# Spreading bias rows by products with ones, and softmax sums on TensorE in two of three attention layers

### What does this kernel compute?

```
# layer 1 (code: layer 0): 16 heads, keys and values from [context, x] (256 keys), 0/1 mask per key
x = out_mlp(rmsnorm(softmax(mask(q @ k.T / 16)) @ v @ out_w + out_b + x)) + x
# layer 2 (code: layer 1): 32 query heads on 8 key heads, 128 context keys, additive mask
x = layernorm(softmax(q @ k.T / sqrt(8) + mask) @ v @ Wo + bo + x) * gamma + beta
# layer 3 (code: layer 2): recurrent time mixing over 128 tokens, 32 heads of 8, then channel mixing
x = x + (groupnorm(scan(k, v, w, r)) * silu(g)) @ Wo.T
x = x + sigmoid(xr2 @ fWr.T) * (relu(xk2 @ fWk.T)**2 @ fWv.T)
# layer 4 (code: layer 3): 16 heads, 128 keys from layernorm(context), mask per key
x = x + tanh(gate) * softmax(mask(Q @ K.T / 4)) @ V @ Wo.T
```

### What was edited?

- Bias rows: the four loads that repeat rows for 128 partitions become one load of all seven rows into one partition. Four products with a row of ones (`cast1` to `cast4`) spread them over the partitions in PSUM, and ACT or DVE copies them out. The first mask is done likewise (`flags0`, `cast0`, `bias0`).
- Layers 2 and 4 (code: 1 and 3): a step `less` on POOL (14 of 16 jobs in layer 2, 5 of 8 in layer 4) or DVE subtracts the maximum for the four heads at once. `exps` is then one activation of 128x512 without bias or sum. The sums come from PE: beside each product with the values, one with a block of ones goes to the other half of the stream's bank. `inv` takes the reciprocal of that half (128x256) after the last `weigh`; `ew` and `sum` are gone in these layers.
- All four lists are new. In layer 2, DVE has 3 of the `copy` steps (11 before) and ACT the others; in layer 3, more of the mixing additions are on DVE and fewer on POOL. The steps that prepare keys and values of layer 4 (`aT`, `k3`, `v3`) stand later in PE's list, behind the recurrence. The ends of two lists are shown after the cut diff.

```diff
 BANKS = 6
+SUMMED_ON_PE = (1, 3,)
...
 NO_PLACE = ("weigh", "gather", "plus", "warm", "fill")
-LAST_READER = dict(turn="copy", g2="gate", scores="mask")
+LAST_READER = dict(turn="copy", g2="gate", scores="mask", cast0="bias0")
...
         nT, x1T, EW, attnT = cm("nT"), cm("x1T"), tm("EW"), cm("attnT")
-        mlpT = per_stream("mlpT", [MT, P])
+        mlp_t = sb("mlpT", [PAIR, MT, P])
+        mlpT = [mlp_t[:, b] for b in range(PAIR)]
+        row_in = mlp_t.rearrange("p b k t -> p (b k t)")[:, 0:len(ROWS) * C]
+        ones_row, flags = H[0][:, 0:P], HN[0].rearrange("p (b s) -> p b s", b=PAIR)
...
         S, E, ET = sb("S", [RING_S, 512]), sb("E", [RING_E, 512]), sb("ET", [RING_T, 4, P])
+        ones_w = {1: sb("ones_w1", [24 + 8 + 24]), 3: sb("ones_w3", [16 + 16 + 16])}
...
         own_bank = [st.enter_context(nc.psum_tensor(f"own{b}", [P, 512], F32)) for b in range(PAIR)]
+        psS = [t[:, C:2 * C].rearrange("p (k t) -> p k t", k=CT) for t in own_bank]
         landed = {n: sem(n + "_landed") for n in (
-            "hA", "hB", "xA", "xB", "c", "m0", "m1", "m3", "s0", "cols", "row_v0", "row_v1", "row_o0", "row_b2", "rows",
+            "hA", "hB", "xA", "xB", "c", "m0", "m1", "m3", "s0", "cols", "rows",
...
+        def cast_span(name):
+            lo = (int(name[4:]) - 1) * 2 * C
+            return lo, min(lo + 2 * C, len(ROWS) * C)
+        def cast_rows(name):
+            lo, hi = cast_span(name)
+            return rowt.rearrange("p r c -> p (r c)")[:, lo:hi]
...
-            def load_row(name, lo, hi, width_=C):
-                load(name, rowt[:, lo:hi, 0:width_], rows[:, lo:hi, 0:width_].partition_broadcast(P))
...
             load("in32", const_t[:, 0:n32], consts[:, 0:n32])
-            load("m0", m0i[:, :, :], m0.partition_broadcast(P))
+            load("m0", m0i[0:1, :, :], m0.partition_broadcast(1))
+            load("rows", row_in[0:1, :], rows.rearrange("o r c -> o (r c)"))
             load_weights("v0", W0t, wl0, *at0["v"])
-            load_row("row_v0", 0, 1)
             load_weights("l1kv", W1t, wl1, at1["k"][0], at1["v"][1])
-            load_row("row_v1", 1, 2, 64)
             load("xA", X_in[:, 0, :], x[:, 0, :])
-            load_row("row_o0", 2, 3)
             load_weights("w1", W0t, wl0, *at0["w1"])
-            load_row("row_b2", 3, 4)
             load("m1", mb1[:, :, :], m1)
-            load_row("rows", 4, 7)
...
                 opens = weighs(layer, b)[0] == ("weigh", layer, b, n)
+                if layer in SUMMED_ON_PE:
+                    pe.wait_ge(*end("zeros"))
...
                                         ET[:, slot(RING_T, (layer, b, n)), s, :], start=opens, stop=False, skip_group_check=True)
+                    for s in range(4):
+                        ins = pe.matmul(psS[b][32 * s:32 * s + 32, ct, :], ones_w[1][:, 24 - 8 * kept:56 - 8 * kept],
+                                        ET[:, slot(RING_T, (layer, b, n)), s, :], start=False, stop=False,
+                                        skip_group_check=True)
...
                                         e, start=(opens and s == 0), stop=False, skip_group_check=True)
+                    for c in range(4) if layer in SUMMED_ON_PE else ():
+                        ins = pe.matmul(psS[b][32 * c:32 * c + 32, s, :], ones_w[3][:, 16 - 16 * second:48 - 16 * second],
+                                        ET[:, slot(RING_T, (layer, b, n - 1 + c // 2)), s * 2 + c % 2, :], start=False,
+                                        stop=False, skip_group_check=True)
...
                     finish(ins)
+                elif name == "cast0":
+                    pe.wait_ge(*end("flags0"))
+                    bank_free(("cast0",))
+                    finish(pe.matmul(whole("cast0")[:, 0:PAIR * P], ones_row[0:1, :],
+                                     flags[0:1, :, :].rearrange("p b s -> p (b s)"), start=True, stop=True))
+                elif name[0:4] == "cast":
+                    pe.wait_ge(*loaded("rows"))
+                    pe.wait_ge(*end("flags0"))
+                    bank_free((name,))
+                    lo, hi = cast_span(name)
+                    finish(pe.matmul(whole(name)[:, 0:hi - lo], ones_row[0:1, :], row_in[0:1, lo:hi], start=True, stop=True))
...
                 job = (layer, b, n)
-                act.wait_ge(*end("mask", *job))
+                act.wait_ge(*end("less" if layer in SUMMED_ON_PE else "mask", *job))
                 exp_place_free(job)
+                if layer in SUMMED_ON_PE:
+                    finish(act.activation(E[:, slot(RING_E, job), :], S[:, slot(RING_S, job), :], ACT.Exp, scale=-1.0))
+                    return
...
                     finish(act.activation(copies[name][b], half(name, b), ACT.Copy))
+                elif name[0:4] == "cast":
+                    act.wait_ge(*made(name))
+                    lo, hi = cast_span(name)
+                    finish(act.activation(cast_rows(name), whole(name)[:, 0:hi - lo], ACT.Copy))
...
+        def less(engine, layer, b, n):
+            engine.wait_ge(*end("mask", layer, b, n))
+            s = S[:, slot(RING_S, (layer, b, n)), :].rearrange("p (h s) -> p h s", h=4)
+            m = nmax[:, slot(RING_S, (layer, b, n)), :].unsqueeze(2).to_broadcast([P, 4, P])
+            engine.tensor_tensor(s, s, m, ALU.subtract).then_inc(done[ENGINE_OF["less", layer, b, n]], 1)
...
                     finish(ins)
+                elif name == "flags0":
+                    dve.memset(ones_row[0:1, :], 1.0)
+                    dve.wait_ge(*loaded("m0"))
+                    finish(dve.tensor_scalar(flags[0:1, :, :], m0i[0:1, :, :], 0.0, None, ALU.is_equal))
                 elif name == "bias0":
-                    dve.wait_ge(*loaded("m0"))
                     dve.memset(mb0[:, :, P:2 * P], 0.0)
-                    finish(dve.tensor_scalar(mb0[:, :, 0:P], m0i[:, :, :], 0.0, -BIG, ALU.is_equal, ALU.mult))
+                    dve.wait_ge(*made("cast0"))
+                    finish(dve.tensor_scalar(mb0[:, :, 0:P], half("cast0"), -BIG, None, ALU.mult))
+                elif name[0:4] == "cast":
+                    dve.wait_ge(*made(name))
+                    lo, hi = cast_span(name)
+                    finish(dve.tensor_copy(cast_rows(name), whole(name)[:, 0:hi - lo]))
...
                 elif name == "v0":
-                    dve.wait_ge(*loaded("row_v0"))
+                    dve.wait_ge(*end("cast1"))
                 elif name == "v1":
-                    dve.wait_ge(*loaded("row_v1"))
+                    dve.wait_ge(*end("cast1"))
...
                     layer = int(name[3])
+                    if layer in SUMMED_ON_PE:
+                        dve.wait_ge(*all_weighed(layer, b))
+                        finish(dve.reciprocal(sumT[b], psS[b][:, :, :]))
+                        continue
...
                     layer = int(name[4])
-                    dve.wait_ge(*end(f"sum{layer}", b))
-                    dve.wait_ge(*all_weighed(layer, b))
+                    if layer in SUMMED_ON_PE:
+                        dve.wait_ge(*end(f"inv{layer}", b))
+                    else:
+                        dve.wait_ge(*end(f"sum{layer}", b))
+                        dve.wait_ge(*all_weighed(layer, b))
...
                     dve.wait_ge(*end("norm1", b))
-                    dve.wait_ge(*loaded("rows"))
+                    dve.wait_ge(*end("cast3"))
...
                         pool.memset(t, 0.0)
+                    for layer, (at, d) in {1: (24, 8), 3: (16, 16)}.items():
+                        if layer in SUMMED_ON_PE:
+                            pool.memset(ones_w[layer][:, 0:at], 0.0)
+                            pool.memset(ones_w[layer][:, at:at + d], 1.0)
+                            pool.memset(ones_w[layer][:, at + d:], 0.0)
```

The last lines of DVE's and PE's lists:

```diff
 DVE_ORDER
-mask3.A1 mask3.A0 fv.B x4.B mask3.A3 x4T.B mask3.A2 q3.B copy3.A1 mask3.B1 mask3.B2 inv3.A mask3.B0 copy3.A2 copy3.A3
-copy3.A0 mask3.B3 ew3.A copy3.B0 inv3.B ew3.B copy3.B2 attn3.A attn3.B o3.A o3.B
+x4.A xcT.B shift0.B xk2.B q3.B square.B mask3.A0 mask3.A1 fv.B x4.B less3.A1 k3.B mask3.A2 mask3.A3 copy3.A1 mask3.B0
+mask3.B1 mask3.B3 mask3.B2 less3.B3 less3.B2 v3.B copy3.B1 inv3.A attn3.A inv3.B attn3.B o3.A o3.B
 PE_ORDER
-fv.B fill9 x4T.B turn3.A1 q3.B scores3.B0 turn3.A2 fill0 turn3.A3 turn3.A0 turn3.B1 weigh3.A3 weigh3.A1 turn3.B2
-sum3.A turn3.B0 turn3.B3 sum3.B weigh3.B1 weigh3.B3 o3.A o3.B
+k3.B x4T.B q3.B turn3.A0 turn3.A1 scores3.B0 v3.B turn3.A2 turn3.A3 weigh3.A1 weigh3.A3 turn3.B0 turn3.B1 turn3.B3
+turn3.B2 weigh3.B1 weigh3.B3 o3.A o3.B
```

More of the change, by code:

```diff
@@ L78 @@
 PE_ORDER = """
[L79 to L88, removed]
@@ L89 @@
-yT.B ynT.A fill1 g2.B o2.A ynT.B xcT.A fill5 o2.B fk.A fr.A fv.A fill8 xcT.B fill4 x4T.A q3.A fk.B scores3.A0 fr.B
-fv.B fill9 x4T.B turn3.A1 q3.B scores3.B0 turn3.A2 fill0 turn3.A3 turn3.A0 turn3.B1 weigh3.A3 weigh3.A1 turn3.B2
-sum3.A turn3.B0 turn3.B3 sum3.B weigh3.B1 weigh3.B3 o3.A o3.B
```

(57 more changed lines are left out.)

### What does the profiler show before the change?

One profiled execution on the slowest core, in us unless ns is written; L12 is line 12 of the kernel. 1 busy time (PEld: TensorE's weight loads), 2 busy tenths in 40 slices (PEclk: granted clock), 3 DMA queues, 4 the chain that ended last, 5 costly groups with the idle time before them and its releaser, 6 DMA issues.

```text
span 162.7 us, 3752 instructions; the slowest of 8 cores (159.5 to 162.7 us)
## 1 busy us (share of the span) xinstructions
PE 140.4 (86%) x1184; PEld 106.0 (65%) x1184; DVE 119.9 (74%) x473; ACT 91.8 (56%) x357; POOL 36.8 (23%) x66
## 2 busy tenths in 40 slices
PE   8865999999899998888699989998998588977783
PEld 3634667798679765464476877997765365855562
DVE  4263999997231579999975769999997885596962
ACT  0149399876404899999966262050205404298970
POOL 0402112305345010001403443606303404000000
PEclk9999999999999999999969999999999999999999
DMA  5578999999400000000000000000000000000001
GB/s 121 144 149 170 226 313 290 236 313 325 158 5 4 0 2 2 4 0 6 2 0 0 4 2 0 4 0 0 2 0 4 0 0 0 4 0 2 0 4 64
DMA packets 5635, 10.41 MB, mean 64 GB/s; under 512 B 1424, under 2 KB 4080, under 8 KB 4976
## 3 DMA queue, kind: packets, MB, share of 16 engines
q1 hardware_dynamic: 5616, 10.18, 22.9%
HBM read 9.91 MB, written 0.26 MB: 63 GB/s over the span
## 4 chain that ended last, share of the span: by engine, by line
PE 31%; DVE 17%; ACT 6%; issue 5%; DVEq 0%
PE ring L465 7%; DVE S L987 5%; ACT E L825 4%; PE ring L678 3%; PE own L472 3%; PE ring L507 3%; PE own L688 2%; PE own L626 2%; DVE ET L1007 2%; PE own L519 1%; PE ring L701 1%; PE ring L472 1%; PE own L707 1%; DVE N L1151 1%; PE own L694 1%
## 5 line engine op out<-in xcount | busy, mean ns | idle before, releaser
L825 ACT ACTIVATE E<-S,nmax 128x128 f32<-128x128 f32 (+1 forms) x128 | 52.8, 415 | 3.4 <-DVE nmax L987 2.7
L987 DVE CUSTOM_DVE_ANT_0 S<-ring,mb 128x128 f32<-128x128 f32 (+1 forms) x128 | 33.0, 319 | 10.4 <-issue 7.5
L507 PE MATMUL ring<-const_t,E 128*128 128x128 f32 x160 | 24.2, 281 | 4.1 <-DVE nmax L987 2.5
L507 PEld LDWEIGHTS ring<-const_t,E 128*128 128x128 f32 x160 | 18.1, 142 | 10.5 <-ACT E L825 6.4
L825 ACT ACTIVATION_READ_ACCUMULATOR E<-S,nmax 128x1 f32 x128 | 24.0, 188 | 0.0
L1007 DVE COPY ET<-ring 128x512 f32<-128x512 f32 x27 | 17.9, 684 | 2.4 <-PE ring L507 2.1
L1325 POOL TENSOR_TENSOR rs<-veps,minus_half 128x1 f32<-128x1 f32 x10 | 5.8, 579 | 35.5 <-DVE veps L1119 30.5
L465 PE MATMUL ring<-nT,w_l 128*128 128x128 f32 x80 | 10.4, 279 | 1.5 <-issue 0.7
L465 PEld LDWEIGHTS ring<-nT,w_l 128*128 128x128 f32 x80 | 9.5, 192 | 2.5 <-issue 1.1
L1178 DVE TENSOR_TENSOR_SCAN early<-wP,early 128x516 f32<-128x516 f32 x8 | 10.6, 1334 | 0.4
L987 DVE DVE_READ_ACCUMULATOR2_ANT nmax<- 128x1 f32 x128 | 10.6, 83 | 0.0
(11 more groups left out here) (188 smaller groups left out, 257.5 us busy)
## 6 DMA issues: line engine op xcount, KB each, us to landing
w_l<-in_wl SPq DMA_DIRECT2D x5, 1024.0 KB, 14.5
hT_in<-in_hin SPq DMA_DIRECT2D x2, 256.0 KB, 6.3
w_l<-in_wl SPq DMA_DIRECT2D x4, 128.0 KB, 4.8
w_l<-in_wl SPq DMA_DIRECT2D x2, 256.0 KB, 8.1
w_l<-in_wl SPq DMA_DIRECT2D x1, 512.0 KB, 13.2
rowt<-in_rows SPq DMA_DIRECT2D x3, 128.0 KB, 9.1
rowt<-in_rows SPq DMA_DIRECT2D x1, 384.0 KB, 13.8
X_in<-in_x SPq DMA_DIRECT2D x2, 128.0 KB, 9.5
```

The source lines that it names most:

```text
L507: ins = pe.transpose(bank("turn", layer, b, n)[:, k, :], e[:, k * P:(k + 1) * P], ident)
L825: ins = act.activation(e[:, h * w:(h + 1) * w], s[:, h * w:(h + 1) * w], ACT.Exp, bias=m[:, h:h + 1], scale=-1.0, accum_out=esum[layer][b] ...
L987: ins = dve.tensor_tensor_reduce(s[:, h * w:(h + 1) * w], ps[:, h * w:(h + 1) * w], bias, -1.0, HUGE, ALU.add, ALU.min, m[:, h:h + 1])
```

### What were the times without the change?

| | us |
|---|---|
| device time, median of 2 runs | 165.46 (164.65 to 166.27) |
| the profiled execution's own time | 164.55 |
| its span, slowest core (all cores) | 162.7 (159.5 to 162.7) |
| TensorE (PE) busy | 140.4 (86%) |
| VectorE (DVE) busy | 119.9 (74%) |
| ScalarE (ACT) busy | 91.8 (56%) |
| GpSimd (POOL) busy | 36.8 (23%) |
| one subtraction-like GpSimd operation on 128x512, L944 | 1.191 |
| chain that ended last: PE, DVE, ACT, issue | 31%, 17%, 6%, 5% of the span |

### What was predicted before the run?

ScalarE and VectorE were taken to bound layer 2 from 70 to 80 us, TensorE from 80, ScalarE layer 4 near the end. Gains of 3, 2, 1 and 1 us make 7: 158.5 us, range 153.5 to 163.5 us.

### Did it help?

Slower: a run takes 3.8% more time than it did.

The kernel after takes 170.94 us (median of 11 runs, 168.9 to 172.09) against 164.65 us before, a ratio of 1.0384 (95% interval 1.0324 to 1.0443). It is slower by 6.3 us, where 158.5 us was forecast. The profiled execution took 171.33 us; its cores span 163.6 to 169.5 us. Some executions fall in a slower state of the chip, as two of the ten before, which took over 176 us, and the ratios are of the fast ones alone.

A forecast was written before the change was run, and what follows sets the result against it.

The forecast's parts named there:

- The spreading of bias rows and mask by products with ones: Early in the kernel: spreading products add some 3 us of TensorE work.
- the lighter loads: At the start of the kernel: loading less gains about 1 us.
- TensorE becomes the bound of layer 2, gain 3 us: Layer 2: gains about 3 us, since TensorE, already 96% busy from 80 us, takes over as the bound.
- a forecast of 3 and 1: About 3 us gained in layer 2, and about 1 from moving layer 4's keys and values out of the full stretch.
- the way to the other side: TensorE carries 9 us more at a lowered clock, reciprocals stall VectorE: 168 us; slower by over 2% had chance 0.04.
- Layer 4, gain 2 us: Layer 4: gains 4 us on ScalarE and gives 2 back to the reciprocal, so 2 us.
- the sums: Layers 2 and 4: doubled weighing products add up to 5.8 and 2.5 us of TensorE, less 1.6 us of removed transposes.
- the reciprocal: After the last weighing, four times, once right before the end: 256 columns at 6 ns each, estimated 1.7 us.
- the subtraction on GpSimd is off the bound: Layers 2 and 4: subtraction goes mostly to GpSimd, about 1.2 us a tile, without setting the pace.

### Why was the prediction wrong?

**What decided.** The forecast was 7 us of gain, and the kernel lost 6.3 us. The prediction weighed the new attention. The spreading of bias rows and mask by products with ones it counted as some 3 us of TensorE work early, which it left out of its sum without a reason, and the lighter loads that come with it as a gain of 1 us. That step failed, and it is the main cause: with the spreading alone put into the kernel before, its orders and attention untouched, the kernel took 171.4 us against 164.68, a ratio of 1.0391. The step costs 6.7 us, where a gain of 1 was forecast. The whole change measured 1.0384. That the two agree so closely is in part chance, since what else the change won and lost nearly cancels, as shown below.

**How it costs that.** The products of one row of ones with one row of data use one partition of TensorE's 128. The engine was busy all through them and behind them, and still its granted clock fell to 0.5 (1.2 GHz), on the slowest core from about 12 to 22 us, on the very stretch that all of layer 1 waits for. Six product instructions took 4.45 us, and the keys, queries and transposes behind them ran at half speed too. With the same products made over 128 partitions, zeros in 127 of them, the clock stood at 2.4 GHz there, the six took 2.42 us, the first stream's layer-1 step came 4.2 us earlier and the kernel took 167.16 us instead of 170.94. The Trainium skill ("TensorE: Matmul & The Clock Gate", "What's actually happening") says that the clock is set by how busy TensorE has been recently, and the same page ("Part 3: Packing small matmuls — row/col tiling") that with fewer than 128 rows in use most of the array sits idle. Read together they fit the trace (10.00 of 10 us busy from 12 to 22 us, at a clock of 0.50): a busy instruction stream isn't a busy array. The runs show what the height of the products does, not by what inside the chip.

**What the clock doesn't explain.** With the clock full, the first stream's layer-1 step (its product with the inverse sums) still comes at 29.3 us, 2.9 us later than the 26.5 before. From TensorE's first scores to that step it takes, as a median over the cores, 17.1 us before (16.5 to 19.6), 17.9 us with the spreading taken out of the kernel after, 19.1 us with the products over 128 partitions and 23.8 us after. So under the new lists the spreading with its copies costs about 1.2 us at full clock, and the low clock 4.7 us more. The rest goes with the new lists: even without any spreading that step came at 28.8 us. Full-height products in the kernel before weren't tried.

**The lighter loads.** They were to gain 1 us. The loads do end some 10 us earlier, but no gain at the start shows: TensorE's first scores began at 9.2 us with the spreading alone, and at 9.0 before. The new orders need the lighter loads, though: with full row loads they took 173.71 us, with waits for the state (3.5 us) and the gate (3.8 us) on the core read.

**TensorE becomes the bound of layer 2, gain 3 us.** TensorE did fill up, and the gain was there before the clock took it. Each core works two sequences, streams A and B. TensorE ran 10.00 of 10 us from 60 to 70 and from 70 to 80 us, and stream A's attention came no sooner: from layer 1's product with the inverse sums of stream B to layer 2's of stream A it took 31.4 us on every core, before 30.4 to 31.7. Stream B caught up 7.5 us. With both clock losses removed (products over 128 partitions, and six products without a use, see below), 78.6 us passed from that step of stream B in layer 1 to its group sum behind the scan of layer 3, before 83.2: a gain of 4.6 us for layers 2 and 3, against a forecast of 3 and 1. How it divides between the merged exponentials and the new lists wasn't tried. These are differences of medians over the cores.

**And that gain was lost to the clock.** A lower clock was named only in the way to the other side, and slower by over 2% had a chance of 4%. In the kernel before, transposes and weighing of stream B fill TensorE up to the next layer. After, on the slowest core they are done by 85.4 us, and TensorE waits for the reciprocal, the layer norm and the shift of one stream after the other (start, length, what):

```profile
86.85 0.44 PE L467 MATMUL own<-const_t,N 128*128 128x128 f32 x2 [0.86 <-POOL N L1001]
87.69 1.13 PE L481 MATMUL own<-w_l,attnT 128*128 128x256 f32 x4 [0.41 <-DVE attnT L1136]
90.81 2.22 PE L645 MATMUL own<-H,w_l 128*128 128x128 f32 x8 [1.99 <-POOL H L1404]
```

It was busy 2.01 us of the 4 from 88 to 92 us. Then its clock is at 0.5 for up to 10 us, on six of eight cores (10 us on four of them, 6.8 and 3.4 us on the others). Two cores had the same gap and kept their clock. Six products without a use in that gap removed the stretch on all cores and brought 168.41 us; with the spreading products over 128 partitions besides, 162.87 us, 1.8 us under before. So layers 2 and 3 kept 0.7 us of their 4.6 (82.5 us between the same two steps of stream B, before 83.2).

**Layer 4, gain 2 us.** Missed: from the group sum of stream B to its product with the inverse sums in layer 4 34.7 us passed, before 34.1. ScalarE did become light (its exponentials took 4.9 us, before 12.3), the sums took 3.4 us of TensorE where 2.5 were forecast, and the reciprocal took 1.75 us where 1.7 were forecast (a copy in its place, 0.42 us, saved 1.3 us there). What failed, as far as one chain can tell, is that the subtraction on GpSimd is off the bound. The chain that ended last, after (start, length):

```profile
152.00 1.18 POOL keys L1364 x2
153.18 2.00 POOL S L983 x2
155.20 0.64 ACT E L855
...
158.68 0.61 DVE S L983
159.32 0.64 ACT E L855
...
160.00 1.26 PE ring L516 x8
...
163.40 1.77 DVE EW L1121
```

It runs through GpSimd's keys and two of its subtractions, 3.2 us, ahead of the exponentials, and at the end through the reciprocal and the product with it. That GpSimd holds up layer 4 is read from this chain; it wasn't tried by moving the subtraction, so the cause stays open there. The reciprocal came to 6.8 ns a column (1.75 us for 256), forecast 6.

**The sum.** In medians over the cores, after against before: 7.3 us lost by layer 1's product with the inverse sums of stream B (5.7 us with the spreading alone in the kernel before); 4.6 us won in layers 2 and 3 and 3.9 of them lost again to the second stretch at half clock; 0.6 us lost in layer 4. Together 7.2 us of loss (7.3 - 4.6 + 3.9 + 0.6), where the median span grew by 7.1 us and the kernel's time by 6.3.

### What carries over to other kernels?

A product with one row of ones is cheap in columns and can still be dear: here TensorE's clock fell to half on it, and what followed paid. If rows have to be spread that way, put zeros in the other partitions and use the full height; putting it where nothing waits is the other way, which wasn't tried here. When a change makes the engines around TensorE faster, look for the gap that it opens behind the last product, and fill it. And when orders and loads change together, try each part on the old kernel too: taking one out of the new kernel measured something else.

### What was not expected of the hardware?

- With the spreading alone put into the kernel before, TensorE, busy for 10.00 of 10 us (30 matmul instructions, six of them over one partition, others over 32 and 128), was granted 0.56 of its clock. The same products over 128 partitions, nearly all of the added values zero, kept it at 1.00 in the kernel after.
- Products of zeros kept the clock up too (the six added between 84 and 90 us: 1.00 on all cores, without them down to 0.50).
- In the kernel after, four cores were at half clock for 10 us from about 90 us on and two not at all, with the same program; these two spanned 163.6 and 163.8 us, the four 167.9 to 169.5 us.
- The clock's record can miss its start: on one core of the kernel after it reads 1.00 from 10 to 18 us, though four 128x256 matmul instructions took 2.08 us there and 1.03 us at full clock.
- A reciprocal of 128x256 took 1.75 us, a copy of it 0.42.
